# Where the transposes of x stand in the attention stage of a graph-attention and mixture-of-experts kernel

**Profile.** How to read it: one execution, slowest core, us unless ns; L and a number is a source line. 1 busy time by engine, 2 the same in 40 slices (tenths; PEclk the granted TensorE clock), 3 DMA queues, 4 the chain that set the end, 5 groups by cost and what they waited for, 6 DMA issues and landing times.

```text
span 891.4 us, 23195 instructions
## 1 busy us (share of the span) xinstructions
PE 797.1 (89%) x6536; PEld 690.9 (78%) x6537; DVE 609.2 (68%) x1695; ACT 371.4 (42%) x744; POOL 505.7 (57%) x505
## 2 busy tenths in 40 slices
PE   7897788898764299999999999999999999899993
PEld 6676666666644299999999899989899898789982
DVE  5899988888988665656666565666476575466652
ACT  2675665664652143333343333333243343333330
POOL 4324878877876744545555454465465454454554
PEclk9999898789875599999999999999999999999997
DMA  6354475385453632323333223233233233233221
GB/s 167 108 169 149 135 252 179 129 256 179 130 186 132 225 105 86 113 75 108 99 89 108 75 82 97 73 106 100 59 106 92 67 111 97 56 113 95 82 66 53
DMA packets 76846, 105.02 MB, mean 118 GB/s; under 512 B 20206, under 2 KB 59246, under 8 KB 76786
## 3 DMA queue, kind: packets, MB, share of 16 engines
q1 hardware_dynamic: 56434, 52.63, 21.2%
q0 software_dynamic: 19776, 50.63, 16.5%
q10 hardware_dynamic: 576, 1.07, 0.3%
HBM read 61.50 MB, written 46.45 MB: 121 GB/s over the span
## 4 chain that ended last, share of the span: by engine, by line
PE 52%; DVE 19%; DMA 13%; issue 9%; POOL 3%; ACT 1%; SPq 1%; DVEq 1%; POOLq 1%; ACTq 0%
PE bank L1463 10%; PE bank L1465 10%; PE bank L1464 10%; PE bank L1490 5%; PE bank L1491 5%; PE bank L1492 5%; DMA wst<-in_L_ffn_W_dram 5%; DMA xs<-out_dram,yidx 4%; DVE wmax L1036 3%; DVE wall L1052 3%; PE bank L1450 3%; DMA out_dram<-xs,yidx 2%; DVE uu L918 2%; POOL disp L589 1%; DVE x1s L921 1%
## 5 line engine op out<-in xcount | busy, mean ns | idle before, releaser
L1463 PE MATMUL bank<-rows,wall 128*128 128x256 f16 (+1 forms) x1136 | 299.2, 268 | 3.5 <-DVE xs L1235 3.5
L1464 PE MATMUL bank<-rows,wall 128*128 128x256 f16 (+1 forms) x1136 | 299.1, 268 | 0.0
L1465 PE MATMUL bank<-rows,wall 128*128 128x256 f16 (+1 forms) x1136 | 299.1, 268 | 0.0
L651 POOL DMA_INDIRECT out_dram<-xs,yidx x128 | 129.4, 1011 | 156.3 <-DVE xs L1251 137.5
L790 ACT ACTIVATE exh<-xs 128x512 f16<-128x512 f32 (+1 forms) x142 | 86.4, 609 | 298.9 <-DVE xs L1235 298.9
L642 POOL DMA_INDIRECT xs<-out_dram,yidx x128 | 135.0, 1055 | 74.8 <-DMA out_dram<-xs,yidx 37.6
L589 POOL DMA_INDIRECT disp<-rows,idx x128 | 134.1, 1048 | 52.6 <-issue 41.9
L1251 DVE SCALAR_TENSOR_TENSOR xs<-bank,gate,xs 128x256 f32<-128x256 f32 (+1 forms) x142 | 66.0, 469 | 127.0 <-DMA xs<-out_dram,yidx 104.2
L1490 PE MATMUL bank<-wall,exh 128*128 x540 | 147.3, 273 | 0.5
L1491 PE MATMUL bank<-wall,exh 128*128 x540 | 147.3, 273 | 0.0
L1492 PE MATMUL bank<-wall,uu 128*128 x540 | 147.2, 273 | 0.0
(11 more groups left out here) (206 smaller groups left out, 1179.9 us busy)
## 6 DMA issues: line engine op xcount, KB each, us to landing
wst<-in_L_ffn_W_dram SPq DMA_DIRECT2D x24, 512.0 KB
x1s<-disp SPq DMA_DIRECT2D x36, 260.0 KB, 2.9
xs<-in_x_dram SPq DMA_DIRECT2D x16, 512.0 KB, 4.9
out_dram<-x1s SPq DMA_DIRECT2D x16, 512.0 KB, 5.4
whs<-disp SPq DMA_DIRECT2D x28, 260.0 KB
adjs<-in_adj_dram SPq DMA_DIRECT2D x16, 128.0 KB, 5.2
disp<-rows,idx POOLq DMA_INDIRECT x128, 4.3
xs<-out_dram,yidx POOLq DMA_INDIRECT x128, 2.8
```

What stands on the lines that cost most here:

```text
L651: v.indirect_dma_start(out_rows, bass.IndirectOffsetOnAxis(ap=tokens_of(t)[:, j:j + 1], axis=0), yr[t % 2][:, j, :], None, bounds_check=T - 1,
L1463: v.matmul(dst, hi, xh[:, k, :], start=(k == 0), stop=False)
L1464: v.matmul(dst, hi, xl[:, k, :], start=False, stop=False)
L1465: last = v.matmul(dst, lo, xh[:, k, :], start=False, stop=(k == KD - 1))
```

**Timings so far.**

| what | before |
|---|---|
| median of three runs | 893.17 us (892.56 to 895.3) |
| the profiled execution, time and span | 893.17 us, 891.4 us |
| TensorE, VectorE, ScalarE, GpSimd busy | 89%, 68%, 42%, 57% |
| TensorE / VectorE / ScalarE busy in 200 to 225 us | 20.67 / 22.55 / 13.72 us |
| the same in 225 to 250 us | 20.45 / 21.27 / 15.55 us |
| granted TensorE clock in these two stretches | 0.93, 0.86 |

**Computes.**

```python
# graph attention, per batch of 64 tokens
n = layernorm(x)
Wh = n @ W                                   # 256 x 256
e = leaky_relu(Wh @ a[:256] + (Wh @ a[256:]).T, 0.2)
att = softmax(where(adj > 0.5, e, -9e15), axis=1)
x = x + elu(att @ Wh)
# mixture of 8 experts, the best two of each token
n = layernorm(x)
logits = n @ Wg + bg
gates = softmax of the top 2 logits, 0 elsewhere
x = x + sum over e of gates[e] * ((silu(n @ W1[e]) * (n @ W3[e])) @ W2[e])   # hidden width 512
```

**Patch.** The transposes of the first half of a group's x, and their copy, stood at the end of the step before; now TensorE does them after the first attention product of the step itself, and ScalarE copies them first of all in the step. The second half follows the second projection instead of the first. ScalarE takes the attention exponentials ahead of all projection copies. TensorE counts the ranks before the second projection. For group 0 TensorE keeps its early transposes.

```diff
 # ScalarE, step(q, k)
+                if front.exists(NG):
+                    x_turned(front, 0)
                 if back.exists(NG):
                     attended_exp(back, 0)
                     attended_exp(back, 1)
@@
                 if old.exists(NG):
                     x1_turned(old, 0)
-                if front.exists(NG):
-                    projected(front, 0)
-                    x_turned(front, 1)
                 if here.exists(NG):
                     att_exp(here)
                 if front.exists(NG):
+                    projected(front, 0)
                     projected(front, 1)
+                    x_turned(front, 1)
                 if old.exists(NG):
                     x1_turned(old, 1)
                 if front.exists(NG):
                     projected(front, 2)
                     projected(front, 3)
-                if Group(q, k + 2).exists(NG) and k >= -1:
-                    x_turned(Group(q, k + 2), 0)
                 if old.exists(NG):
                     norm2(old, 0)
@@
-            x_turned(Group(0, 0), 0)
             run_steps(act, step)
@@
 # TensorE, step(q, k)
                 if back.exists(NG):
                     attend(back, 0)
+                if front.exists(NG) and k >= 0:
+                    turn_x(front, 0)
+                if back.exists(NG):
                     attend(back, 1)
                     attend(back, 2)
                     attend(back, 3)
@@
                 if front.exists(NG):
                     project(front, 0)
-                    turn_x(front, 1)
                 if old.exists(NG):
                     turn_x1(old, 0)
+                if k % 2 == 0 and Group(q, k - 4).exists(NG):
+                    ranks(Group(q, k - 4))
                 if front.exists(NG):
                     project(front, 1)
-                if k % 2 == 0 and Group(q, k - 4).exists(NG):
-                    ranks(Group(q, k - 4))
+                    turn_x(front, 1)
                 if old.exists(NG):
                     logits(old, 0)
                     turn_x1(old, 1)
                 if front.exists(NG):
                     project(front, 2)
                     project(front, 3)
-                if Group(q, k + 2).exists(NG) and k >= -1:
-                    turn_x(Group(q, k + 2), 0)
                 if old.exists(NG):
                     logits(old, 1)
```

**Estimate beforehand.** The prediction took VectorE to set the pace in the attention stage, up to about 280 us. Steady steps gain nothing and two start gains of about 0.5 us give 893.2 - 1.0 = about 892 us; forecast 892.2 us, 888.5 to 896.5.

**After the run.** Slower: a run takes 0.52% more time than it did.

The change made the kernel slower: 898.73 us (895.65 to 902.21) against 893.41 us (891.62 to 896.7), ratio 1.0052, 95% interval 1.0036 to 1.0068, so 5.3 us. The execution that was profiled took 906.31 us, 7.6 us over its median, with a span of 904.6 us; so positions inside the trace are compared here, and not the two spans.

The account below looks back on a forecast made before the run.

Parts of the forecast that it names:

- the later projections: Second-half projections in the steady attention steps come later behind the exponentials; slacks hold, so seven steady pairs of groups move by nothing.
- the last projection's copy: ScalarE's last projection copy in a steady step: its end moves from 193.12 to near 195 us.
- slack at the diagonal: VectorE's diagonal starts at 197.62 us, after the copy it needs, estimated to end near 195 us, so the slack holds.
- the score product: TensorE's score product in a steady step: end moves from 201.26 to about 203 us; VectorE takes it at 204.08 us.
- early exponentials: At the attention start, copies of 0.44 and 0.48 us go from before the exponentials at 45.43 us; net gain about 0.5 us.
- an earlier weight split: At the start of the attention stage, splitting weights earlier once gives about 0.5 us more.
- the sum for the start of the attention stage: Two gains of about 0.5 us each at the start of attention, 1.0 us in all: 893.2 to about 892 us.
- "a net gain": At the attention start, two copies leave the front of the exponentials, a transpose set of about 0.5 us joins: about 0.5 us.
- The rival that it named: Score-product slack of about 1 us fails; VectorE waits 0.5 us in each of 14 groups, 899 us; chance of slower 0.20.
- none of VectorE's waits from 50 us on was for an exponential: In the attention stage, between 50 and 280 us, VectorE waits almost only for the weight transfer, 10.0 us in 6 waits.

**Why the prediction was wrong.**

**Main cause.** The change made the kernel 5.3 us slower by lengthening the first steps of the attention stage, where late projections and a fallen TensorE clock reach VectorE. With the old order kept in the first three steps and the changed one everywhere else the kernel took 893.86 us, ratio 1.0003 (0.9985 to 1.0021). With the changed order in those three steps alone it took 901.44 us, ratio 1.007 (1.0047 to 1.0094); the kernel before measured 894.36 us beside both. From the first to the third score addition on VectorE there are 20.78 us before and 25.97 us after the change, and 0.85 us come back in the next step.

**Which part of it.** The copy of the second half of x, behind the exponentials. When that half alone was put back, that time fell from 25.97 to 20.83 us. The exponentials moved ahead by themselves gave 23.65 us, the whole new order of the second half 24.32 us, the first half's new place 20.84 us. The mechanism in the first full step: ScalarE takes its list in order. It waited 2.84 us at the exponentials for VectorE's maxima and only then did two projection copies and the copy of the second half, 0.58 us, without which TensorE can't project tiles 2 and 3. TensorE idled 2.32 us, its granted clock fell from 1.00 to 0.50, and eight projection matmuls took 3.49 us instead of 1.99. The last projection's copy ended at 30.35 instead of 26.81 us; the diagonal on VectorE and the expert weights' split on ScalarE (begun at 27.27 before, at 30.25 us now) waited for it. That step took 3.27 us more. In the second step the diagonal had slack enough (4.1 us before the change, 1.6 us after it); there the score product (TensorE's matmul with the diagonal, whose result the score addition reads) came late, and the step took 1.92 us more.

**The clock's share.** In the first full step the granted clock was 1.00 from 24 to 26 us, while TensorE stood idle, then 0.68, then 0.50 from 28 to 30 us, and 0.97 and 1.00 in the two stretches behind, with TensorE busy. The Trainium skill (TensorE: Matmul & The Clock Gate, "Part 1: The HAM clock gate") says that the slow level is the default and that activity lifts it. The trace agrees in that 0.50 follows the idle stretch and 0.97 and 1.00 steady work; an equal wait did not always bring the fall. With only the second half's order changed, TensorE waited the same 2.32 us in both steps, and the clock fell behind the first wait but stayed at 1.00 behind the second. Its first step took 12.95 us (13.01 with the whole change, 9.74 before), its second 11.37 us (12.96 and 11.04). So in the second step the wait by itself cost 0.3 us and the fallen clock 1.6 us (the two kernels also differ in the first half's place, which moved alone changed this step by less than 0.1 us): 0.85 us in the eight projection matmuls (2.86 instead of 2.01 us) and the rest in TensorE's work between them and the score product. With the exponentials alone moved ahead, too, the second step had a wait of 1.96 us with the clock at 1.00 behind it, and took 11.06 us. In the first step the clock fell in each of these kernels, so that its share there is not separated; from the matmuls (3.49 instead of 1.99 us) I estimate 1.5 us of the 3.27. Whether the loss of one kernel changes with it from one execution to the next is not shown, as each kernel has one trace.

**What was right.** The prediction took VectorE to set the pace in the steady steps and said that the later projections would be absorbed there. They were: second to eighth weight maximum 199.03 us before, 198.93 us after, and with the old order in the first three steps TensorE waited 20.6 us for the copy of x behind them while the time stayed that of before. The sizes were off, though. Counted from the score addition of the step (187.71 us before, 192.72 us after), the last projection's copy ended 3.4 us later, where about 1.9 us were forecast, so that 1.1 us of the 4.5 us of slack at the diagonal were left; the score product ended 0.3 us later, where 1.7 us were forecast. The prediction said that early exponentials save about half a microsecond once, and an earlier weight split another half; in the step behind the first three, 0.85 us came back in all.

**The step that failed** is the sum for the start of the attention stage, "a net gain" of about 0.5 us and 0.5 us more for the weight split, 1.0 us in all, against a loss of 4.3 us in the trace. It put what late projections cost in the first steps at nothing. It read VectorE's waits from 50 us on, and took the slack of a steady step (copy done at 193.12 us, diagonal at 197.62 us, 4.5 us) for the slack of all. In the first full step the copy was done at 26.81 us and the diagonal ran at 27.90 us: 1.1 us of slack. VectorE's waits in the first 50 us before the change, which it left out:

```profile
DVE diag L877 <- ACT whs L704: 2.4, 1, 2.4
...
DVE ee L884 <- PE bank L1333: 2.3, 2, 1.2
```

After the change, in the first 55 us:

```profile
DVE ee L882 <- PE bank L1331: 5.2, 3, 3.1
DVE diag L875 <- ACT whs L704: 4.2, 2, 2.2
```

Second, it counted two copies that leave the front of the exponentials as gained time, from the one step at 45 us, and there time did come back. In the first full step such copies had filled ScalarE's wait for the maxima, so that nothing was gained by moving them: the exponentials began 1.80 us after the score addition before (21.46 to 23.26) and 1.77 us after it now (21.89 to 23.66).

**The rival that it named**, late copies and a lower TensorE clock that together make VectorE wait half a microsecond for the scores in each of 14 groups, 899 us in all, came near the measured 898.73 us, but not by its count: the steady stretch did not grow in the changed kernel, where VectorE waited for the scores once, 1.73 us at 244.39 us with the clock at 0.50, and not 14 times. What it named did happen in one step of the start, the second, where the wait grew from 1.16 to 3.07 us. The prediction also said that none of VectorE's waits from 50 us on was for an exponential; one was, 0.2 us long, which changes nothing.

**What stays open.** With the second half put back the ratio was 1.0031 (1.0002 to 1.0059), and with the first half moved alone 1.0037 (1.0008 to 1.0067), while their distances from the first to the third score addition were those of before within 0.06 us. Both intervals begin just above 1, so the times by themselves do not give the whole loss to the second half. In the second of these traces the last weight maximum and the first transposes of the expert stage lie 55.3 us apart (53.0 before), with a 1.9 us wait for a small weight table to come back from memory, which may be chance. That the first half's place costs 2 to 3 us outside the first three steps is not shown; the kernel with the old order in the first three steps has that place in all later ones and lost nothing. From the first transposes of the expert stage to the end of the span there were 587.6 us before, 594.9 us after, and 588.2 to 594.0 us in the six others: single executions differ there by more than the loss, so that these traces do not show whether that stage has a share.

**What to carry to other kernels.**

Before a pipeline's order is changed, read its first two or three steps by themselves: a slack of 4.5 us in the steady part was 1.1 us in the first full step, and a TensorE that has just waited may work at half clock there. In an in-order list, don't put an instruction that waits for another engine (here 2.84 us) ahead of a copy that is ready and that a third engine needs. Where start and steady part want different orders, the unrolled first steps can have their own.

**What the runs showed of the hardware.**

Behind a TensorE wait of 2.32 us the granted clock was halved for about 3 us (1.00, then 0.68 and 0.50), and eight matmuls took 3.49 us instead of 1.99. The fall did not follow every such wait: with only the second half's order changed, after the second wait of 2.32 us, the clock stayed at 1.00 from 40 to 44 us, and the same eight matmuls took 2.01 us; with the whole change it was 0.57 there, and they took 2.86 us. The step around them took 11.37 us in the first case and 12.96 us in the second.
